# Splitting an exponential into two f16 halves: high half by a second exponential from the score bank instead of a copy

**Trace summary.** How to read it: one execution, slowest core, us unless ns; L and a number is a source line. 1 busy time by engine, 2 the same in 40 slices (tenths; PEclk the granted TensorE clock), 3 DMA queues, 4 the chain that set the end, 5 groups by cost and what they waited for, 6 DMA issues and landing times.

```text
span 680.8 us, 14868 instructions
## 1 busy us (share of the span) xinstructions
PE 579.8 (85%) x5160; PEld 391.8 (58%) x5160; DVE 520.5 (76%) x1156; ACT 411.2 (60%) x842; POOL 435.8 (64%) x464
## 2 busy tenths in 40 slices
PE   0177558999889999988899999999999889978886
PEld 0056436655556665545566666566667667655665
DVE  6875997768998577899877867998768767773664
ACT  3677365454456645435584776475857677849683
POOL 5768698547585534568574677575848667749542
PEclk9988888999999999999999999999999999987899
DMA  6464213332112313231213133233211332321100
GB/s 218 142 196 138 78 57 97 78 109 68 70 32 72 110 35 108 74 120 45 75 52 105 49 95 91 69 89 90 83 44 53 83 96 60 101 64 45 40 10 25
DMA packets 61371, 55.58 MB, mean 82 GB/s; under 512 B 8512, under 2 KB 49472, under 8 KB 61296
## 3 DMA queue, kind: packets, MB, share of 16 engines
q1 hardware_dynamic: 61296, 54.63, 27.0%
HBM read 48.11 MB, written 6.48 MB: 80 GB/s over the span
## 4 chain that ended last, share of the span: by engine, by line
PE 47%; DVE 21%; POOL 12%; issue 10%; ACT 6%; DMA 2%; SPq 1%; POOLq 0%; DVEq 0%; ACTq 0%
PE gate_ps L1157 13%; PE up_ps L1157 11%; POOL pr_lo L654 5%; PE y_ps L1178 4%; PE y_ps L1180 4%; PE y_ps L1179 4%; PE av_ps L1263 3%; DVE gate_ps L896 2%; PE score_ps L1217 2%; POOL h_lo L619 2%; DVE mx L944 2%; PE score_ps L1237 2%; DVE now L1074 2%; DVE th L903 2%; DVE hb L915 2%
## 5 line engine op out<-in xcount | busy, mean ns | idle before, releaser
L654 POOL TENSOR_TENSOR pr_lo<-pr,pr_hi 128x512 f16<-128x512 f32 x120 | 142.7, 1195 | 51.2 <-ACT pr_hi L781 48.6
L619 POOL TENSOR_TENSOR h_lo<-hb,h_hi 128x512 f16<-128x512 f32 (+1 forms) x125 | 126.9, 1016 | 66.1 <-ACT h_hi L730 65.8
L722 ACT ACTIVATE th<-gate_ps 128x512 f32<-128x512 f32 (+1 forms) x125 | 63.5, 508 | 123.7 <-PE gate_ps L1157 116.9
L1178 PE MATMUL y_ps<-w_hi,h_hi 128*128 128x256 f16 x400 | 110.2, 275 | 7.4 <-POOL h_lo L619 7.2
L1180 PE MATMUL y_ps<-w_hi,h_lo 128*128 128x256 f16 x400 | 110.2, 276 | 0.0
L1179 PE MATMUL y_ps<-w_lo,h_hi 128*128 128x256 f16 x400 | 110.1, 275 | 0.0
L1157 PE MATMUL gate_ps<-xT_hi,w_hi 128*128 128x512 f16 (+1 forms) x250 | 85.8, 343 | 16.8 <-DVE th L903 16.6
L944 DVE TENSOR_REDUCE mx<-score_ps 128x2 f32<-128x512 f32 x112 | 76.9, 686 | 26.6 <-PE score_ps L1217 25.7
L896 DVE SCALAR_TENSOR_TENSOR gate_ps<-th,gate_ps 128x512 f32<-128x512 f32 (+1 forms) x110 | 63.7, 579 | 41.3 <-ACT th L722 40.9
L776 ACT ACTIVATE pr<-score_ps 128x512 f32<-128x512 f32 x128 | 75.2, 588 | 25.1 <-PE score_ps L1237 17.8
L1157 PE MATMUL up_ps<-xT_hi,w_hi 128*128 128x512 f16 (+1 forms) x250 | 86.0, 344 | 1.7 <-DVE hb L915 1.5
(11 more groups left out here) (181 smaller groups left out, 1345.2 us busy)
## 6 DMA issues: line engine op xcount, KB each, us to landing
cb<-c_scratch SPq DMA_DIRECT2D x24, 256.0 KB, 3.4
qz<-experts SPq DMA_DIRECT2D x13, 384.0 KB, 3.9
arena<-experts SPq DMA_DIRECT2D x12, 384.0 KB, 3.7
cb<-c_scratch SPq DMA_DIRECT2D x28, 128.0 KB, 3.2
ks<-k_scratch SPq DMA_DIRECT2D x96, 32.0 KB, 1.9
qz<-q_scratch SPq DMA_DIRECT2D x96, 32.0 KB, 1.9
cb<-c_scratch SPq DMA_DIRECT2D x12, 224.0 KB, 3.0
cb<-c_scratch SPq DMA_DIRECT2D x12, 192.0 KB, 2.7
```

Of the source, the lines that this page charges most:

```text
L619: nc.gpsimd.tensor_tensor(h_lo[t % (LAG + 1)][:, 0:tok], hb[t % 2][:, 0:tok], h_hi[t % (LAG + 1)][:, 0:tok], ALU.subtract).then_inc(h_lo_r ...
L654: nc.gpsimd.tensor_tensor(pr_lo[(8 * m + e) % 3][:, :], pr[e % 2][:, :], pr_hi[e % 4][:, :], ALU.subtract).then_inc(pr_lo_ready, 1)
L1178: nc.tensor.matmul(dst, rows_hi, w_hi[:, 2, j, :], start=(j == 0 and b % 2 == 0), stop=False, skip_group_check=True)
```

**Old kernel.**

- time, median of 3: 686.52 us (683.15 to 687.58)
- the profiled execution's own time: 682.57 us
- its span: 680.8 us, mean granted TensorE clock 0.976 of full
- TensorE busy: 579.8 us (85%)
- VectorE busy: 520.5 us (76%)
- GpSimd busy: 435.8 us (64%)
- ScalarE busy: 411.2 us (60%)
- float32 exponential, line 776: 128 times, mean 588 ns, 75.2 us
- copy to f16, line 781: 128 times, mean 630 ns, 80.6 us
- subtraction on GpSimd, line 654: 120 times, mean 1195 ns, 142.7 us

**Reference program.**

```
x = x + wkv_scan(w, u, layernorm(x), ctx)           # recurrence over 128 positions
x = x + moe(layernorm(x))                           # 16 experts, top 6, and a shared one
x = x + attention(layernorm(x), ctx, ctx)           # 8 heads of 16 channels, 256 x 256 scores
x = x + ball_ffn(x)

def attention(q, k, v):                             # per sample and head
    attn = einsum('bct,bcs->bts', q * scale, k * scale)
    attn = softmax(attn, axis=-1)
    return einsum('bts,bcs->bct', attn, v)
```

**Change tried.** ScalarE reads each exponential's score bank twice: first it writes the exponential to `pr_hi` in f16, then the same exponential to `pr` in float32. The copy from `pr` to `pr_hi` is gone, and with it ScalarE's wait for its own `exp_read`. The wait for the `pr` buffer (`pr_lo_ready`, `pr_lo_late`) now stands between the two activations, and the wait for the `pr_hi` buffer (`av_done`) ahead of the first. `exp_read`, which also frees the score bank for TensorE, is raised by the second activation. The subtractions wait for both semaphores.

```diff
                     act.wait_ge(score_written, no)
+                    score = score_ps[score_bank[("exp", m, e)]]
+                    if 8 * m + e >= 4:
+                        act.wait_ge(av_done, 8 * m + e - 3)
+                    nc.scalar.activation(pr_hi[e % 4][:, :], score[:, :], ACT.Exp, scale=1.0 / CH).then_inc(pr_hi_ready, 1)
                     if 8 * m + e >= 2:
                         act.wait_ge(pr_lo_ready, low_parts(8 * m + e - 1)[0])
                         if low_parts(8 * m + e - 1)[1]:
                             act.wait_ge(pr_lo_late, low_parts(8 * m + e - 1)[1])
-                    nc.scalar.activation(pr[e % 2][:, :], score_ps[score_bank[("exp", m, e)]][:, :], ACT.Exp,
-                                         scale=1.0 / CH).then_inc(exp_read, 1)
-                    act.wait_ge(exp_read, 8 * m + e + 1)
-                    if 8 * m + e >= 4:
-                        act.wait_ge(av_done, 8 * m + e - 3)
-                    nc.scalar.activation(pr_hi[e % 4][:, :], pr[e % 2][:, :], ACT.Copy).then_inc(pr_hi_ready, 1)
+                    nc.scalar.activation(pr[e % 2][:, :], score[:, :], ACT.Exp, scale=1.0 / CH).then_inc(exp_read, 1)
...
                     pool.wait_ge(pr_hi_ready, 8 * m + e + 1)
+                    pool.wait_ge(exp_read, 8 * m + e + 1)
...
                     dve.wait_ge(pr_hi_ready, 8 * m + e + 1)
+                    dve.wait_ge(exp_read, 8 * m + e + 1)
```

**Effect.** New time over old: 1.0054, so slower.

The changed kernel takes 687.83 us (median of 20 runs, 684.9 to 692.11) against 684.08 us for the kernel before (20 runs, 680.46 to 687.58). The ratio is 1.0054, 95% interval 1.0041 to 1.0067: slower by about 3.7 us. The prediction was 684 us and a gain of some 2 us, counted from 686.52 us, the median of the first three of those 20 runs; the time lies inside the range, the sign is wrong.

The account below looks back on a forecast made before the run. TensorE was taken to bound the kernel from about 200 to 560 us, a loop of ScalarE and the low-half subtraction the last 120 us; 4 - 3 - 3 = -2 us gave 684 us, range 677 to 691.

Parts of the forecast that it names:

- the sign: Whole kernel: a gain of some 2 us; chances: faster by over 1% 0.24, within 1% 0.57, slower by over 1% 0.19.
- The step that failed: TensorE's waits for score banks: 16 existing waits, 9.3 us in all, each grow by 0.5 us, 8 us; +4 us expected.
- The half: TensorE's longer waits for score banks: half of the added 8 us is absorbed in waits that follow, leaving +4 us.
- the prediction's strongest way to the other side: Score banks: every late release stalls TensorE, new waits appear, nothing is absorbed; +10 us, less 3 in the tail, 693 us.
- ScalarE's saving: All 128 score tiles: a pair takes 1.06 us instead of 1.16; 13 us of ScalarE, nearly all off the path.
- The last samples: Loop over one buffer, 2.6 us for two score tiles: ScalarE's four activations, about 2.2 us, set it afterwards; -3 us.
- From 560 to 640 us: Before the last samples: GpSimd's subtractions get inputs with smaller gaps than the copy's 0.1 to 0.3 us; -3 us.

**Why the prediction was wrong.**

**The main cause.** The change came out slower because a score bank is now freed only after the second of two activations. ScalarE holds it 1.08 us instead of 0.60 us; there are two such banks, and TensorE, which works in order, stops whenever its next score tile finds one held. Its matmuls' waits for ScalarE at the score banks rose from 2.3 us in 5 places to 12.0 us in 28. With the second activation made to read another tile's high half in place of the bank, and the bank freed by the first, the kernel took 681.04 us; with those same activations and the bank freed by the second, 689.25 us. In the kernel before, freeing the bank one activation later and changing nothing else made it 692.16 us against 684.48. More score banks than two were not tried.

Most of the time was lost after the stretch in which TensorE is fullest. The starts of ScalarE's tanh in the expert layer show where (us, one profiled execution each):

| kernel | 1st | 97th | 121st |
|---|---|---|---|
| before | 38.13 | 490.29 | 588.79 |
| the change | 39.08 | 493.45 | 597.20 |
| second activation from another tile, bank freed by it | 39.04 | 494.29 | 598.01 |
| kernel before, bank freed by the copy | 39.04 | 493.48 | 597.55 |
| second activation from another tile, bank freed by the first | 39.04 | 490.69 | 590.04 |
| the change in the last two samples alone | 39.04 | 491.85 | 591.83 |

From the 97th to the 121st the three kernels that free the bank late take 103.7 to 104.1 us, the other three, which up to there free it early, 98.5 to 100.0 us. Up to the 97th the late ones lose 2.2 to 3.1 us against the kernel before. In the kernel before, TensorE was busy 88% of the time from 500 to 600 us, so a late release costs time before the waiting engine is full. Of the 24 new matmul waits counted below, 10 stand before 400 us and 14 after 520 us.

The Trainium skill says of matmuls ("Perfetto Trace Analysis", section Matmuls) that independent groups should rotate through different PSUM banks, so that one is emptied while the next is filled. The trace agrees: with two banks the rotation hid a read of 0.60 us except in 5 places, and left 28 waits behind one of 1.08 us.

**The step that failed.** The prediction named this mechanism, took the 16 waits that weight loads and matmuls of the exponentials' tiles had in the kernel before (9.3 us), let each grow by 0.5 us, 8 us in all, and expected half to be absorbed: +4 us. That cost measured 0.0101, the ratio of the changed kernel (1.0054) less that of the kernel with the second activation from another tile and the bank freed by the first (0.9953), or 6.9 us. What failed is the count of waits, which did not stay at 16. By the prediction's own count they became 40 and 26.2 us, so 16.9 us were added and not 8. The half was about right: 6.9 us of time are 0.41 of 16.9. The wait of a weight load is often hidden behind matmuls that still run; of the matmuls' own waits, 9.7 us more than before, little was absorbed.

Followed tile by tile through both traces, 4 of the 5 matmul waits stay and 24 are new. In the kernel before these 24 matmuls had started 0.06 to 0.53 us after the read of their bank ended, all but one of them within the 0.48 us by which the hold grew. In 8 of them the weight load had already waited for the bank; in the other 16 neither load nor matmul had. New waits beside the old ones, with nothing absorbed, were also the prediction's strongest way to the other side, at 693 us; it was right about the new waits and too high in time.

**ScalarE's saving: right, and off the path.** Two activations that do not depend on each other were expected to take 1.06 us where exponential and dependent copy took 1.16; they took 0.97 (starts at 525.34, 525.83 and 526.31). ScalarE's busy time fell by 15.2 us, 13 expected, and bought next to nothing where TensorE was nearly full, 94 to 98% busy from 300 to 500 us: with the bank freed early, from the 1st tanh to the 97th is 451.7 us, against 452.2 before. The Trainium skill ("ScalarE: Activation LUTs", section What ACT_TABLE_LOAD costs) gives 186 ns + 0.833 ns per element for an activation with immediate scale and bias, and about 93 ns of overlap between neighbours. By that page an activation of 512 elements would take 612 ns, an estimate, and a pair of starts would lie some 520 ns apart. The trace shows 596 and 599 ns and starts 480 to 490 ns apart, so the overlap here is some 110 to 120 ns.

**The last samples: the gain came, but ScalarE does not set the new pace.** There the loop was exponential, copy, subtraction, 2.6 us for two score tiles, and the high half was expected to leave it, so that ScalarE's four activations (2.2 us) would set the pace, 0.35 us less for each of eight pairs: -3 us. With the change in the last two samples alone the kernel took 682.18 us, 2.4 us less than before (1.4 to 3.5). The chain there no longer alternates between the copy and GpSimd's subtraction; TensorE's own work leads it, not ScalarE's. Nor was the gain the same for every pair: near the end two tiles took 1.9 to 2.7 us instead of 2.3 to 2.6, and in the slowest place 5.2 instead of 5.0.

**From 560 to 640 us: too much.** Another -3 us was expected from smaller gaps ahead of GpSimd's subtractions. All gains together, the late release taken out, are 0.0047 x 684.48 = 3.2 us (2.0 to 4.5), going by the kernel with the second activation from another tile and the bank freed by the first (ratio 0.9953). The last two samples alone account for 2.4 of them, with 0.9 us of matmul waits at held banks still in that. About 0.8 us is left for everything earlier, and the intervals do not tell it from nothing. Single executions cannot settle it: the kernel before and the one with the change in the last two samples alone are the same up to those samples, and reached them at 641.13 and 644.20 us. Whether this part of the gain would be larger with other slots was not tried.

In sum: forecast +4 - 3 - 3 = -2 us; measured about +6.9 - 2.4 - 0.8 = +3.7 us, where the 0.8 is what the other terms leave. The cost came out 2.9 us too small and the gains 2.8 us too large, and either error alone would have turned the forecast's sign. That 687.83 us lies inside the stated range is owed to the width of the range.

**What to carry to other kernels.**

Before a producer's buffer is read twice, ask what frees it: an engine that saves time but frees a buffer later can cost more on the engine that refills it. When a hold grows, existing waits are only a part of the price; count also the uses that now find the buffer free by less than the added hold, here 24 new waits beside 5. If a change helps in one stage and harms in another, as here in the last two samples and in those before, apply it in the first alone: here that kernel took 682.18 us, against 684.48 us without the change and 687.83 us with it throughout.

**What the runs showed of the hardware beyond the expectations.**

ScalarE's score activations of 128x512 read from PSUM took 588 to 599 ns in the mean of each whole kernel (605 and 610 ns over the last two samples, in the kernel with the change there alone); those read from SBUF took 627 ns (exponential, f16 to float32) and 630 ns (copy, float32 to f16). With float32 in and f16 out on both sides it is 592 to 596 ns from PSUM (exponential) against 630 ns from SBUF (copy). From SBUF, exponential and copy differ by 3 ns, so the source, some 30 ns, shows more than the function. The same types were not run through the same function from both.

A second whole read of the same PSUM bank by ScalarE, right behind the first, cost nothing that shows in the kernel's time beyond its own: 687.83 us with it, and 689.25 us with the second activation's input from SBUF instead. The two reads took 596 and 599 ns in the mean, against 588 ns for the single read in the kernel before.
